# Query projection with stationary weights in a fused attention and FFN layer

### Which function is being tuned?

```python
x = x + attn(layernorm(x))
x = x + ffn(layernorm(x))
# attn: the part that the change touches
c_q = rms(x @ w_q_down.T) * q_norm_w               # 192 latents
q_nope = c_q @ w_q_nope.T                          # 16 heads x 128
q_rope = rope(c_q @ w_q_rope.T)                    # 16 heads x 64, q*cos + rotate_half(q)*sin
c_kv = rms(x @ w_kv_down.T) * kv_norm_w            # 64 latents
k_rope = rope(x @ w_k_rope.T)                      # 64, shared by all heads
attn = softmax((q @ k.T) * (128 + 64) ** -0.5)     # k_nope = c_kv @ w_k_nope.T
out = (attn @ (c_kv @ w_v_up.T)) @ w_o.T
```

### What does the change do?

The queries are projected with the weights as the stationary operand, so they come out as channels x tokens. The columns of the weights are regrouped: 64 latent channels of two heads make 128 (task `Qc`), and the rotated channels of four heads, first and second halves apart, make 2 x 128 (task `Qr`). GpSimd rotates four heads in that layout (`rope`) with tables that are transposed once at the start; ScalarE and GpSimd split the result (`rhi`, `rlo`). The split parts lie in staging tiles, and SyncE issues DMAs from SBUF to SBUF (`mc`, `mr`) that put them where the logits read them: 2 per `mc`, 8 per `mr`, each four times a batch. Groups 0 and 1 of a batch are made in the iteration before, groups 2 and 3 in its own. All orders of tasks are written anew, and SyncE's tasks have an order of their own.

```diff
-                    elif kind == "Q":
-                        g, t = k // 2, k % 2
...
-                        cols = slice(512 * g, 512 * (g + 1))
-                        last = pairs(dst[:], [(ca_hi[:, tok(t)], wa_hi[:, cols]),
...
-                    else:
-                        pe.wait_ge(qtok_ready, n.at(8, k + 1))
-                        for h in range(QUAD):
-                            last = pe.transpose(dst[:, tok(h)], qtok[k % 4][:, h, :], ident[:])
+                        at = (NH * KVC if kind == "Qr" else 0) + 256 * k
...
+                        for i in range(2):
+                            cols = slice(at + P * i, at + P * (i + 1))
+                            last = pairs(dst[:, S * i:S * (i + 1)],
+                                         [(wa_hi[:, cols], ca_hi[:]), (wa_lo[:, cols], ca_hi[:]),
+                                          (wa_hi[:, cols], ca_lo[:]), (wb_hh[:, cols], cb[:]),
+                                          (wb_lo[:, cols], cb[:])])
...
+                elif kind == "rope":
...
+                    u, r = qraw[k % 2], rp[k % 2]
+                    pool.tensor_tensor(r[:], u[:], trig[:, 0:1, :].to_broadcast([P, 2, S]),
                                        ALU.mult).then_inc(qr_parts, 1)
+                    pool.tensor_tensor(rx[:, 0, :], u[:, 1, :], trig[:, 2, :], ALU.mult).then_inc(qr_parts, 1)
+                    pool.tensor_tensor(rx[:, 1, :], u[:, 0, :], trig[:, 1, :], ALU.mult).then_inc(qr_parts, 1)
+                    pool.wait_ge(qr_parts, n.at(12, 3 * k + 3))
+                    pool.tensor_tensor(r[:], r[:], rx[:], ALU.add).then_inc(rope_done, 1)
+                elif kind == "rlo":
...
+                    pool.tensor_tensor(st_r[:, :, 1, :], rp[k % 2][:], st_r[:, :, 0, :],
+                                       ALU.subtract).then_inc(rlo_ready, 1)
...
+                    elif kind == "Qr":
+                        wait(act, rope_done, n.at(NQ, k - 1))
+                        act.activation(qraw[k % 2][:], src[:].rearrange("p (f s) -> p f s", f=2), ACT.Copy,
+                                       scale=1.0 / UP).then_inc(front_act, 1)
                     else:
+                        wait(act, qc_moved[(k - 2) % NQ], 32 * (n.const + (k >= 2)))
+                        act.activation(stage_c[k % 2][:, :, 0, :], src[:].rearrange("p (i s) -> p i s", i=2),
                                        ACT.Copy, scale=1.0 / UP).then_inc(front_act, 1)
+                elif kind == "rhi":
...
+                    act.activation(stage_r[k % 2][:, :, 0, :], rp[k % 2][:], ACT.Copy).then_inc(rhi_ready, 1)
...
+                        low(stage_c[k % 2][:, :, 1, :], src[:].rearrange("p (i s) -> p i s", i=2),
+                            stage_c[k % 2][:, :, 0, :], 1.0 / UP).then_inc(front_dve, 1)
...
+            def move_c(n, g):
...
+                for odd in range(2):
+                    sp.dma_start(q[n.parity][0:KVC, QUAD * g + odd:QUAD * g + QUAD:2].rearrange("p h w s -> p h (w s)"),
+                                 stage_c[g % 2][KVC * odd:KVC * (odd + 1)].rearrange("p i w s -> p i (w s)")
+                                 ).then_inc(qc_moved[g], 16)
+
+            def move_r(n, g):
...
+                for i in range(QUAD):
+                    for half in range(2):
+                        at = KVC + 32 * half
+                        sp.dma_start(q[n.parity][at:at + 32, QUAD * g + i].rearrange("p w s -> p (w s)"),
+                                     stage_r[g % 2][32 * i:32 * (i + 1), half].rearrange("p w s -> p (w s)")
+                                     ).then_inc(qr_moved[g], 16)
...
+SP_ORDER = [
+    ("~wo", 2, 0), ("xf", 0, 1), ("mc", 2, 0), ("mr", 2, 0), ("xb", 0, -1), ("mc", 3, 0), ("~wo", 3, 0),
+    ("mr", 3, 0), ("mc", 0, 1), ("mr", 0, 1), ("mc", 1, 1), ("mr", 1, 1), ("store", 0, -1),
+]
...
             def logits(n, h):
                 if h % QUAD == 0:
 
+                    g = h // QUAD
+                    pe.wait_ge(qc_moved[g], 32 * (n.const + 1))
+                    pe.wait_ge(qr_moved[g], 128 * (n.const + 1))
```

More of the change, by code:

```diff
@@ L85 @@
-    ("Q", 6, 1), ("high", 3, -1), ("exp", 13, 0), ("hi", 12, 0), ("QT", 4, 1), ("Q", 7, 1), ("exp", 14, 0),
-    ("hi", 13, 0), ("QT", 5, 1),
+    ("exp", 15, -1), ("hi", 14, -1), ("~dnT", 0, 0), ("~dnT", 1, 0), ("exp", 0, 0), ("hi", 15, -1),
+    ("OT", 0, -1), ("~dnT", 2, 0), ("Qr", 2, 0), ("hi", 0, 0), ("exp", 1, 0), ("Qc", 2, 0), ("~dnT", 3, 0),
+    ("exp", 2, 0), ("hi", 1, 0), ("Qr", 3, 0), ("~upB", 0, 0), ("~upB", 1, 0), ("OT", 1, -1), ("~wo", 0, 0),
+    ("exp", 3, 0), ("~wo", 1, 0), ("hi", 2, 0), ("Qc", 3, 0), ("rhi", 2, 0), ("xT", 0, 1), ("OT", 3, -1),
@@ new lines @@
+    ("~abs", 1, 0), ("hi", 3, 0), ("~n", 0, 0), ("exp", 4, 0), ("D", 0, 1), ("OT", 2, -1), ("D", 1, 1),
+    ("hi", 4, 0), ("exp", 5, 0), ("~wo", 2, 0), ("~wo", 3, 0), ("exp", 6, 0), ("hi", 5, 0), ("rhi", 3, 0),
[3 rows of a table added]
+    ("~dnB", 0, 0), ("tanh", 0, -1), ("up", 2, -1), ("exp", 10, 0), ("tanh", 1, -1), ("Qc", 1, 1),
+    ("rhi", 0, 1), ("high", 0, -1), ("hi", 10, 0), ("exp", 11, 0), ("up", 3, -1), ("tanh", 2, -1),
+    ("rhi", 1, 1), ("hi", 11, 0), ("high", 1, -1), ("~n", 3, 0), ("tanh", 3, -1), ("exp", 12, 0),
@@ L87 @@
+    ("high", 2, -1), ("high", 3, -1), ("exp", 13, 0), ("hi", 12, 0), ("exp", 14, 0), ("hi", 13, 0),
+    ("~dnB", 1, 0),
 ]
 DVE_ORDER = [
[3 rows of a table removed]
[L92 to L100, removed]
@@ L101 @@
-    ("down", 0, -1), ("lo", 13, 0),
[3 rows of a table added]
+    ("lo", 3, 0), ("~levels", 7, 0), ("max", 5, 0), ("~levels", 8, 0), ("~levels", 9, 0), ("OT", 2, -1),
+    ("max", 6, 0), ("scale", 0, 1), ("norm", 0, 0), ("scale", 1, 1), ("max", 7, 0), ("lo", 4, 0), ("lo", 5, 0),
+    ("~levels", 10, 0), ("~levels", 11, 0), ("cT", 0, 1), ("proj", 0, -1), ("~levels", 12, 0), ("max", 8, 0),
+    ("KT", 0, 1), ("ln2", 0, -1), ("lo", 6, 0), ("max", 9, 0), ("x2T", 0, -1), ("lo", 7, 0), ("~levels", 13, 0),
+    ("~values", 1, 0), ("max", 10, 0), ("poly", 0, -1), ("lo", 8, 0), ("norm", 1, 0), ("Qc", 0, 1),
@@ L102 @@
+    ("lo", 9, 0), ("max", 11, 0), ("poly", 1, -1), ("gelu", 0, -1), ("poly", 2, -1), ("~bound", 0, 0),
+    ("max", 12, 0), ("gelu", 1, -1), ("poly", 3, -1), ("gelu", 2, -1), ("lo", 10, 0), ("Qc", 1, 1),
+    ("max", 13, 0), ("lo", 11, 0), ("~nscale", 0, 0), ("gelu", 3, -1), ("max", 14, 0), ("lo", 12, 0),
+    ("norm", 2, 0), ("max", 15, 0), ("down", 0, -1), ("lo", 13, 0),
 ]
 POOL_ORDER = [
-    ("Q", 7, 0), ("ln1", 0, 1), ("~blocks", 1, 0), ("D", 0, 1), ("D", 1, 1), ("ln2", 0, -1), ("Q", 0, 1),
@@ L105 @@
-    ("Q", 1, 1), ("Q", 2, 1), ("~bound", 0, 0), ("Q", 3, 1), ("low", 0, -1), ("low", 1, -1), ("~nscale", 0, 0),
-    ("Q", 4, 1), ("low", 2, -1), ("low", 3, -1), ("Q", 5, 1), ("Q", 6, 1),
+    ("ln1", 0, 1), ("rope", 2, 0), ("rope", 3, 0), ("~blocks", 1, 0), ("rlo", 2, 0), ("D", 0, 1), ("D", 1, 1),
+    ("rlo", 3, 0), ("ln2", 0, -1), ("rope", 0, 1), ("~bound", 0, 0), ("rope", 1, 1), ("rlo", 0, 1),
+    ("low", 0, -1), ("rlo", 1, 1), ("low", 1, -1), ("low", 2, -1), ("~nscale", 0, 0), ("low", 3, -1),
+]
@@ L120 @@
-FRONT_KINDS = ("xT", "D", "KT", "cT", "Q", "QT")
+    ("ln1", 0), ("wd", 0), ("ln1x", 0), ("xT", 0), ("wd", 1), ("tab", 0), ("D", 0), ("D", 1), ("mb", 0),
+    ("scale", 0), ("ra", 0), ("mb", 1), ("rb", 0), ("scale", 1), ("ma", 0), ("ra", 1), ("ma", 1), ("rb", 1),
+    ("wscale", 0), ("cT", 0), ("upT", 0), ("wsplit", 0), ("upT", 1), ("KT", 0), ("wsplit", 1), ("Qr", 0),
+    ("rope", 0), ("Qc", 0), ("mc", 0), ("rhi", 0), ("rlo", 0), ("mr", 0), ("upT", 2), ("wsplit", 2), ("upT", 3),
+    ("Qr", 1), ("rope", 1), ("wsplit", 3), ("Qc", 1), ("mc", 1), ("rhi", 1), ("rlo", 1), ("mr", 1),
@@ L121 @@
+    ("blocks", 0), ("abs", 0), ("levels", 0), ("levels", 1), ("levels", 2), ("levels", 3), ("levels", 4),
+    ("levels", 5), ("levels", 6), ("ub", 0),
+]
+FRONT_TASKS = ("ln1", "ln1x", "xT", "D", "scale", "KT", "cT", "Qr", "rope", "rhi", "rlo", "mr", "Qc", "mc")
+PREP_ROLES = ("wd", "tab", "ma", "mb", "ra", "rb", "ub", "upT", "wo", "n", "upB", "dnT", "dnB")
+W_SPLIT = (2, 0, 3, 1)
+FRONT_KINDS = ("xT", "D", "KT", "cT", "Qr", "Qc")
 BACK_KINDS = ("OT", "proj", "x2T", "up", "down")
@@ L131 @@
 BACK = sequence(PE_ORDER, BACK_KINDS)
-ACT_LAST = ("xT", "D", "Q", "up")
+ACT_LAST = ("xT", "D", "Qr", "up")
 FRONT_DVE = [j for j in FRONT if j[0] not in ACT_LAST]
@@ L235, in build @@
         cb = sb("cb", [P, S], F16)
-        qtok = [sb(f"qtok{i}", [P, QUAD, HD]) for i in range(4)]
-        qr = [sb(f"qr{i}", [P, 2, QUAD, ROPE]) for i in range(2)]
+        trig = sb("trig", [P, 3, S])
+        qraw = [sb(f"qraw{i}", [P, 2, S]) for i in range(2)]
+        rp = [sb(f"rp{i}", [P, 2, S]) for i in range(2)]
+        rx = sb("rx", [P, 2, S])
+        stage_c = [sb(f"stage_c{i}", [P, 2, 2, S], F16) for i in range(2)]
+        stage_r = [sb(f"stage_r{i}", [P, 2, 2, S], F16) for i in range(2)]
         nmax = sb("nmax", [P, 2, QT, 2])
@@ L253, in build @@
         late = sb("late", [P, 10240])
```

(149 more changed lines are left out.)

37 lines of the change are left out of this document (8 added, 29 removed), and 45 rows, old and new, of tables (ACT_ORDER, DVE_ORDER, PE_ORDER).

### What does the profiler show before the change?

The page is one execution under the profiler, slowest core; times in us unless marked ns, Lnnn a source line. Parts: engine busy times, 40 slices in busy tenths (PEclk is TensorE's granted clock), DMA queues, the critical chain, the costliest instruction groups (busy, mean ns, idle before and its releaser), DMA issues.

```text
span 1153.0 us, 25120 instructions
## 1 busy us (share of the span) xinstructions
PE 962.1 (83%) x9399; PEld 760.7 (66%) x9399; DVE 832.7 (72%) x1752; ACT 852.9 (74%) x2209; POOL 532.5 (46%) x866
## 2 busy tenths in 40 slices
PE   2647666989898989898999989898989888989664
PEld 1415445768686768686777767686868676868542
DVE  1687957768686868787778777687868687877732
ACT  1537545878888787978788878788887879787824
POOL 1396423554636363636454544636363726362201
PEclk9858888999999999999999999999999999999985
DMA  5400100000000000000000000000000000000000
GB/s 131 138 0 19 37 1 1 1 29 1 29 2 27 4 1 30 1 29 2 29 2 29 1 29 1 29 2 29 2 24 7 1 29 2 28 2 20 1 19 9
DMA packets 24150, 22.41 MB, mean 19 GB/s; under 512 B 5656, under 2 KB 22752, under 8 KB 24032
## 3 DMA queue, kind: packets, MB, share of 16 engines
q1 hardware_dynamic: 23120, 20.39, 5.8%
q10 hardware_dynamic: 912, 0.43, 0.1%
HBM read 16.62 MB, written 4.19 MB: 18 GB/s over the span
## 4 chain that ended last, share of the span: by engine, by line
PE 40%; ACT 29%; DVE 13%; issue 9%; DMA 4%; POOL 3%; SPq 1%; POOLq 0%; ACTq 0%; DVEq 0%
PE bank L1009 31%; ACT pr L635 9%; ACT quant L695 5%; DMA xf<-L_attn_x_in 4%; ACT pt_hi L643 3%; ACT qtok L673 3%; PE bank L1187 3%; DVE nmax L894 3%; ACT late L710 2%; ACT quant L704 2%; DVE pt_lo L737 2%; DVE late L737 1%; PE bank L1138 1%; PE bank L1125 1%; ACT quant L700 1%
## 5 line engine op out<-in xcount | busy, mean ns | idle before, releaser
L635 ACT ACTIVATE pr<-bank,ebias,small 128x256 f32<-128x256 f32 x512 | 284.8, 567 | 38.2 <-DVE ebias L897 36.6
L894 DVE TENSOR_REDUCE nmax<-bank 128x2 f32<-128x512 f32 x256 | 175.1, 684 | 53.2 <-PE bank L1009 52.8
L643 ACT ACTIVATE pt_hi<-bank 128x512 f16<-128x512 f32 x256 | 153.0, 598 | 76.2 <-PE bank L1187 50.5
L1187 PE MATMUL bank<-ident,pr 128*128 128x128 f32 x1024 | 159.3, 279 | 52.9 <-ACT pr L635 52.9
L737 DVE SCALAR_TENSOR_TENSOR pt_lo<-bank,pt_hi 128x512 f16<-128x512 f32 x256 | 174.2, 680 | 18.7 <-ACT pt_hi L643 18.4
L1187 PEld LDWEIGHTS bank<-ident,pr 128*128 128x128 f32 x1024 | 119.8, 142 | 81.9 <-ACT pr L635 68.4
L552 POOL TENSOR_TENSOR qr<-qtok,rope 128x256 f32<-128x256 f32 x128 | 97.8, 764 | 140.1 <-ACT qtok L673 124.8
L1009 PE MATMUL bank<-c_hi,pt_hi 128*128 128x64 f16 x1024 | 118.9, 195 | 21.4 <-DVE pt_lo L737 19.2
L1009 PEld LDWEIGHTS bank<-c_hi,pt_hi 128*128 128x128 f16 x1024 | 95.0, 99 | 38.4 <-DVE pt_lo L737 34.4
L673 ACT ACTIVATE qtok<-bank 128x512 f32<-128x512 f32 x128 | 76.8, 600 | 57.2 <-PE bank L1009 57.2
L737 DVE SCALAR_TENSOR_TENSOR late<-bank,late 128x512 f16<-128x512 f32 x128 | 86.6, 682 | 44.8 <-ACT late L677 28.0
(11 more groups left out here) (180 smaller groups left out, 2651.5 us busy)
## 6 DMA issues: line engine op xcount, KB each, us to landing
xb<-L_attn_x_in SPq DMA_DIRECT2D x16, 256.0 KB, 3.3
out<-ob SPq DMA_DIRECT2D x16, 256.0 KB, 2.2
xf<-L_attn_x_in SPq DMA_DIRECT2D x15, 256.0 KB, 3.3
wo_n<-L_attn_w_o_in SPq DMA_DIRECT2D x4, 512.0 KB, 4.8
quant<-L_attn_w_q_nope_in SPq DMA_DIRECT2D x1, 1536.0 KB, 9.1
quant<-L_ffn_up_kernel_in SPq DMA_DIRECT2D x1, 1024.0 KB, 5.1
quant<-L_ffn_down_kernel_in SPq DMA_DIRECT2D x1, 1024.0 KB, 5.6
quant<-L_attn_w_q_rope_in SPq DMA_DIRECT2D x1, 768.0 KB, 9.5
```

The lines of the kernel that those rows point to most:

```text
L635: last = act.activation(pr[h % 2][:, t, :], l_bank[h % 2][:, S * t:S * (t + 1)], ACT.Exp, scale=inv_s, bias=ebias[:, h % 2, t:t + 1], accu ...
L643: act.activation(pt_hi[h % 2][:].rearrange("p k s -> p (k s)"), t_bank[h % 2][:], ACT.Copy, scale=PLIFT).then_inc(pt_hi_ready, 1)
L894: dve.tensor_reduce(nmax[:, h % 2, :, 0], l_bank[h % 2][:].rearrange("p (t s) -> p t s", t=QT), AX.X, ALU.max, negate=True).then_inc(max_f ...
L1187: last = pe.transpose(t_bank[h % 2][:, S * k + P * t:S * k + P * (t + 1)], pr[h % 2][:, t, tok(k)], ident[:])
```

### What were the times without the change?

| what | before |
|---|---|
| time, median of 3 runs | 1157.55 us (1157.04 to 1158.23) |
| the profiled execution | 1155.04 us, span 1153.0 us |
| PE busy | 962.1 us, 83% |
| ACT busy | 852.9 us, 74% |
| DVE busy | 832.7 us, 72% |
| POOL busy | 532.5 us, 46% |
| chain that ended last | PE 40%, ACT 29%, DVE 13%, issue 9%, DMA 4%, POOL 3% |
| mean granted TensorE clock | 0.937 of full speed |

### What was predicted before the run?

The prediction took the kernel as bound by TensorE, with ScalarE and VectorE woven tightly through it. From 1157.5 us it took 48 us (3 us over 16 batches) and 2 us ahead of the first batch: about 1108 us, range 1080 to 1140.

### What happened to the run time?

The kernel now needs 3.0% less time.

The changed kernel takes 1121.92 us (1119.61 to 1124.18), against 1157.55 us: ratio 0.9704, 95% interval 0.9684 to 0.9723, so 35.6 us or 3.0% faster. Taking the start of each batch's first exponential from the traces, the third to the sixteenth batch begin from 250.8 to 1048.8 us before and from 242.7 to 1019.4 us after: 798.0 / 13 = 61.4 us a batch before, 776.7 / 13 = 59.7 after. So 21.3 us were won in 13 steady batches, 8.1 us ahead of them, 1.7 us in the tail.

A forecast was written before the change was run, and what follows sets the result against it.

The forecast's parts named there:

- TensorE bounds the kernel, so the 32 transposes, at most 5 us a batch, are the first term: Steady batch: TensorE, busy 60.80 of 65 us, sets the pace; removing 32 fp32 query transposes frees at most 5 us.
- ScalarE loses 2.4 us and VectorE 2.7 us a batch: Query evacuations per batch: ScalarE 16 become 8 plus 4 copies, 2.4 us less; VectorE 8 low parts become 4, 2.7 less.
- 2.5 to 3.5 us a batch, 48 us, and 2 us ahead of the first batch: Total gain: 3 us over each of 16 batches, 48 us, plus 2 us for fewer queries ahead of the first batch.
- The end of a batch stays: store, then the next load, in front of VectorE's statistics: Batch end: store, then the next load of 2.84 us, on one queue ahead of VectorE's statistics, remains unchanged.
- The moved queries might come late: Groups 2 and 3 arrive late; heads 8 and 12 wait perhaps 2 us each beyond savings, near 1180 us; slower: 0.10.

### Why the total was right and the reasons only half

The forecast was 1108 us, within 1080 to 1140; 1121.9 us were measured. The main cause of the measured 35.6 us is that ScalarE and VectorE evacuate fewer queries, in the stretch of each batch where the feed-forward layer keeps ScalarE full (21.73 of 22.00 us before). In the kernel before, with nothing else changed, cutting the query evacuations after the transposes to a quarter of their width took the time from 1157.1 to 1133.8 us, 23 us; on ScalarE alone, 13 us. A steady batch went from 61.4 to 59.9 us by it, and the whole change brought it to 59.7. That cut is a little deeper than the change's (2.6 us a batch on ScalarE for 2.3, 3.2 on VectorE for 2.7) and acts in 14 of 16 batches. Leaving out three quarters of the fp32 query transposes alone gave 5 us, and both together 26.5.

The other 9 us lie for the most part ahead of the third batch, which begins 5.8 us earlier in the changed kernel than with both cuts, and 8.1 us earlier than in the kernel before. With the transposes put back into the changed kernel it begins 4.1 us later again; the rest no run takes apart.

These prices were not taken at one clock. In the 13 steady batches the granted clock was at half for 34 us in the kernel before, for 44 us without three quarters of the transposes and for 17 us with the short evacuations. Half the clock is half the work of TensorE (four transposes took 0.85 us for 0.44), so by an estimate at most 5 us were lost to the clock when the transposes were left out, and at most 8.5 of the 23 us of the short evacuations came back through it. At an even clock that would leave at least some 15 us for the evacuations and at most 10 for the transposes: the order holds, by a smaller distance.

Point by point:

- *TensorE bounds the kernel, so the 32 transposes, at most 5 us a batch, are the first term.* This is the step that failed. It came from a mean over 65 us, in which TensorE looked busiest. Cut by stretches, TensorE idles 3.4 us in the 22 us that ScalarE fills, and a little in the rest of the batch too. With three quarters of the transposes left out it was busy some 2 us a batch less, spread over all stretches, and nearly all of that became idle time: 42 us of work left out, 5 us gained.
- *ScalarE loses 2.4 us and VectorE 2.7 us a batch.* Right in size: the new evacuations take 0.60, 0.59 and 0.63 us, four of each instead of sixteen of 0.60. It stood behind TensorE in the reasoning and is the greater part.
- *2.5 to 3.5 us a batch, 48 us, and 2 us ahead of the first batch.* Too much for the steady batches: 1.6 us in each of 13. Ahead of the first batch it was 2.3 us and in the first two batches 5.7 together, near the forecast. Part of the missing time is shown: TensorE's idle time in ScalarE's stretch rose from 3.4 to 6.4 us in the batches read, its granted clock was at half for longer (85 us of the 13 batches for 34), and the work behind the wait ran slower. With idle places filled by products of constants the changed kernel took 1107.7 us, 14 us less, and a steady batch 58.3. Not all of this is new, since the kernel before also loses some clock (0.98 over 600 us, after 0.95, filled 1.00); it was not run with its own idle places filled.
- *The end of a batch stays: store, then the next load, in front of VectorE's statistics.* Right: that load is still in the chain, 3.57 us in the batch read for 2.84 before.
- *The moved queries might come late.* They did not, though half of them, not most, are moved a batch ahead: TensorE shows no wait for these DMAs in the steady batches, and none of them stands in the chain that ended last.

What removing the transposes did do shows in the new arrangement. There TensorE is full for 28 us of a batch, and the same 32 transposes put back cost 43 us, 46 with the clock kept up: 1164.7 us, slower than the kernel before, and 1153.9 with the clock up, much the same as it. So the prices do not add up across the two kernels: 5 us for three quarters of the transposes where half of the query work was not yet moved, 43 us for all of them where it was. The evacuations are the main cause counted from the kernel before; counted from the changed kernel, the gain hangs on the transposes being gone. Four more copies a batch on ScalarE cost 31 us among the queries made in its full stretch and 10 us among those made while TensorE is full, but up to 18 of the 31 us are clock by an estimate from its mean of 0.92 for 0.95. So the new arrangement, which makes half of the query work at the start of a batch, is a gain only with the transposes gone, while their removal on its own was worth little.

The measured time met the range in part by luck: the reasoning was led by TensorE, the gain of a steady batch was half of the forecast, and the clock had no term.

On the clock, the Trainium skill's page "TensorE: Matmul & The Clock Gate", section "HAM oscillation — how this bites in real kernels", describes a loop whose wait lets the clock fall in every round, and takes half of the throttled time as the penalty. By that rule a mean of 0.95 over 600 us, a tenth of it at half clock, would cost an estimated 30 us in these 600 alone; the filler shortened a steady batch from 59.7 to 58.3 us, 14 us in 600, so here the measurement halves the rule. Part of the half-clock time is time in which TensorE waits anyway: it worked in 65 of the 85 us at half clock. What else takes from the rule, the filler's own cost perhaps, is open.

### What carries over to other kernels?

Before pricing removed work, cut a steady batch into stretches by which engine is full, and price each operation in the stretch where it runs: an average over a batch named the wrong engine here. Expect work taken from an engine that waits in its stretch to return as idle time, and on TensorE as a lower clock behind the wait. Where TensorE must wait for another engine inside a loop, a few products of constants in the wait can be worth more than the next saving (14 us here). And compare variants at the same granted clock, or say by how much it differs.

### What was not expected of the hardware?

Adding 40 products a batch to TensorE made the kernel 14 us faster, since the granted clock stayed at 1.00 instead of 0.75 in the stretch where it waits.

VectorE's GELU step with two SBUF operands got slower without a change to it: the mean of its 64 operations rose from 794 to 964 ns, while the median stayed at 693. Before and after (min, median, max):

```profile
L984 DVE SCALAR_TENSOR_TENSOR quant<-quant x64: 691/693/1136, 227.9 to 1140.7; 128x512 f32<-128x512 f32 x64
...
L1052 DVE SCALAR_TENSOR_TENSOR quant<-quant x64: 681/693/1402, 221.9 to 1110.2; 128x512 f32<-128x512 f32 x64
```

The slow ones in the batch read run beside GpSimd: one from 579.39 to 580.60 us starts within an operation of the rotation that ends at 580.06, one from 583.14 to 584.54 us within the low part of the rotated queries, which ends at 583.98. The Trainium skill's page "SBUF — State Buffer", section "SBUF: two separate sides", says that the two engines take a shared pair of ports in turn, whole instructions at a time; the trace agrees as far as these two can show it, since each ends some 0.55 us after the GpSimd operation that it started beside. What this costs the kernel was not tried; ScalarE waited only 2.4 us for such a step in 12 batches.
